# First products of a mixture of experts in float32 from the row before its layer norm, mean and root applied behind

## The chip, the cores and the metric

The kernel runs on the eight cores of one Trainium2 chip, each with its own TensorE (matrix products into the eight PSUM banks), VectorE, ScalarE, GpSimd and SyncE (DMA issue). The cores do not talk to each other. The metric is the device time of the slowest core in microseconds.

## The reference

Four sequences of 256 tokens, 256 channels. Stage one is a selective state space model over a context, gated by the normalised input; stage two a mixture of 32 experts of 96 units each, the best eight per token. Cut to what matters:

```python
# stage one: x [4, 256, 256]
state = state * exp(dt * A) + (dt * u) * B        # 16 states per channel, 256 steps
y = (state * C).sum(states) + D * u
x = x + tanh(g_xattn) * y * silu(layernorm(x))
# stage two
xn = layernorm(x)
w = softmax of the 8 largest of (xn @ gate_w.T), zero elsewhere
h = silu(xn @ w_gate) * (xn @ w_up) * w
x = x + tanh(g_ffn) * (h @ w_down)
```

## The kernel before, in words

Each core computes 128 tokens (T) of one sequence, in two halves of 128 channels (H = 2, index h or k). The program of each engine is written out by hand, with semaphores; an engine runs its list strictly in order.

**Front.** Projection, convolution, SiLU, the time step dt and its product du with u. For the 16 states, taken in pairs (STEPS = 8 pairs): pair 0 is scanned over all 256 tokens (full_decay, cut, full_drive, full_scan); for pairs 1 to 7 the effect of the earlier 128 tokens is put in as a start state. For a pair s, TensorE makes exponents (L951, fp32 matmuls of 256 columns), ScalarE takes hist_decay (L513), GpSimd multiplies by du (leave_both, L370), TensorE makes the start state (states, L966, fp32 matmuls of one column, four per pair) and adds it to the drive that VectorE wrote (L732); ScalarE makes own_decay (L519), VectorE scans (L744) and multiplies by the row of C (L753), and TensorE adds the products, transposed, into Y (add_products, L976), with token on the partition.

**Join.** VectorE multiplies Y by the transposed gate szT (L780), adds x (L783) and takes the statistics (L785, L787); ScalarE takes logarithm and exponential for the root of the variance (L603, L605); VectorE normalises (L790); TensorE transposes xn (L1043); ScalarE and VectorE split it in two fp16 parts xhi and xlo (L609, L794 to L800). Meanwhile TensorE runs fillers (keep_awake, L855: 512 columns of zeros; keep_pace, L862).

**Experts.** The 3072 units are cut in 8 chunks of 3 blocks of 128 units. gate(c) and up(c) (product_of, L1076 and L1083) are split products: high weight times xhi, low weight times xhi, high weight times xlo, each fp16, 18 matmuls of 128 columns. Weights come in fp32 by DMA into wgu and wd, ScalarE copies the fp16 high part (split_high, L530; split_high_half, L536; split_high_down, L547) and GpSimd subtracts for the low part (split_low, L379; split_low_half, L387; split_low_down, L392). The parts live in slots of tiles that the front has finished with. Behind the products: silu(c) on ScalarE (L619), the product with the routing weight and with up on VectorE (weighted, L825, L829), and a split of h (hidden_high L625 on ScalarE, L840 on VectorE) for down(c) (L1110, nine fp16 matmuls of 256 columns); for chunks 0 and 1 (WHOLE = 2) down is plain fp32 (L1100, three matmuls). PSUM holds three gate banks and three up banks in turn, so gate(c) waits for silu(c - 3) and up(c) for h of c - 3. Order on TensorE: gate 0, up 0, gate 1, up 1, routing, then gate(c + 2), up(c + 2), down(c), at the end two downs. Routing (L803 to L819) is a chain of small VectorE instructions.

An fp32 matmul stands in the trace as two records.

Of the kernel before, what the change touches and what calls it, by code (L numbers as in the profile page):

```python
# [43 lines left out]
WHOLE = 2  # L44

FILL_START, FILL_CONV, FILL_DT, FILL_STEP, FILL_NORM = 8, 2, 1, 4, 2
# [13 lines left out]
def build(nc, first, small, eye, later, dt_w, sel, xz, xr, w_gu, w_dn, out):  # L60
    with ExitStack() as stack:
# [13 lines left out]
        xrs = sb("xrs", [P, DI])  # L75
# [21 lines left out]
        szT = sb("szT", [P, DI])  # L97
# [7 lines left out]
        softplus = sb("softplus", [P, max(3 * H * (L + 1), 4 * CU + DI)])  # L105
# [19 lines left out]
        def slot(c):  # L125
            flat = (early[:, :], ET[:, :, :, :, :].rearrange("p s h k d -> p (s h k d)"),
                    X[:, :, :, :].rearrange("p n h t -> p (n h t)"))[max(0, c // 2 - 1)]
            i = c if c < 4 else c % 2
            return flat[:, i * 2 * H * CU:(i + 1) * 2 * H * CU].bitcast(F16).rearrange(
                "p (a w k c) -> p a w k c", a=2, w=2, k=H)  # L130
# [14 lines left out]
        xnT = sb("xnT", [P, H, T])  # L145
# [11 lines left out]
        hh = softplus[:, 2 * CU:4 * CU].rearrange("p (c u) -> p c u", c=2)  # L157
        hT = sb("hT", [P, 2, 2, CU], F16)

        ob = softplus[:, 4 * CU:4 * CU + DI]  # L160
# [32 lines left out]
        pszT = ps[:, 3, 0:DI]  # L193
# [16 lines left out]
        yz = ps[:, 3, 0:DI]  # L210
# [6 lines left out]
        def pxT(k):  # L217
            return ps[:, (4, 6)[k], 0:T]
# [4 lines left out]
        def U(c):  # L223
            return ps[:, SUMS + c % SUMS, 0:CU]

        weT = ps[:, 6, 0:T]
# [17 lines left out]
        zn_ready, ez_done, ez_log, z_sigmoid, sz_ready, szT_psum, szT_ready = (  # L244
            sem("zn_ready"), sem("ez_done"), sem("ez_log"), sem("z_sigmoid"), sem("sz_ready"),
            sem("szT_psum"), sem("szT_ready"))
# [22 lines left out]
        xnT_psum, xnT_kept, lg_ready, lg_kept, mx8_ready, nmx_ready, rep_ready, mask_ready = (  # L269
            sem("xnT_psum"), sem("xnT_kept"), sem("lg_ready"), sem("lg_kept"), sem("mx8_ready"), sem("nmx_ready"),  # L270
# [37 lines left out]
        def _(pool):  # L308
            nc.gpsimd.memset(zeros[:, :], 0.0).then_inc(zeros_set, 1)  # L309
            nc.gpsimd.memset(ev[:, :, L:].rearrange("p h o -> p (h o)"), 0.0).then_inc(ev_zero, 1)  # L310
            nc.gpsimd.memset(eps[:, :], EPS).then_inc(eps_set, 1)

# [62 lines left out]
            def split_low(c, w):  # L375

                pool.wait_ge(high_done, 2 * c + w + 1)
# [6 lines left out]
            def split_low_half(c, w, k):  # L384

                pool.wait_ge(high_done, 2 * c + w + 1)
# [3 lines left out]
            def split_low_down(c):  # L390
                pool.wait_ge(high_down, c - WHOLE + 1)
# [13 lines left out]
            split_low_half(0, 0, 1)  # L405
            leave_both(4)
            split_low_half(0, 1, 0)
            split_low_half(0, 1, 1)
            leave_both(5)
            split_low_half(1, 0, 0)  # L410
            leave_both(6)
            split_low_half(1, 0, 1)
            split_low_half(1, 1, 0)
# [8 lines left out]
            split_low(6, 0)  # L422
            split_low(6, 1)
            split_low_down(2)
            split_low_down(3)
            split_low_down(4)
            split_low(7, 0)
            split_low(7, 1)
            for c in range(5, CHUNKS):
                split_low_down(c)  # L430

        @block.scalar
        def _(act):
# [66 lines left out]
            full_decay(1, 0)  # L500
            act.wait_ge(tail_psum, 1)
# [3 lines left out]
            full_decay(1, 1)  # L505
# [17 lines left out]
            def split_high(c):  # L523

                act.wait_ge(gu_in[c], 16)
                if c in (4, 5):
                    act.wait_ge(S_ready, STEPS - 1)
                elif c >= 6:
                    act.wait_ge(y_added, STEPS)
# [4 lines left out]
            def split_high_half(c, w):  # L534
                act.wait_ge(gu_in[c], 16)
                nc.scalar.activation(slot(c)[:, 0, w, :, :].rearrange("p k c -> p (k c)"),  # L536
# [20 lines left out]
            split_high_half(0, 0)  # L557
            hist_decay(3)
            own_decay(4)
            own_decay(5)  # L560
            split_high_half(0, 1)
            hist_decay(4)
            own_decay(6)
            own_decay(7)
            split_high_half(1, 0)
            hist_decay(5)
            own_decay(8)
            own_decay(9)
            split_high_half(1, 1)
            hist_decay(6)  # L570
            own_decay(10)
            own_decay(11)
            act.wait_ge(z_minus, 1)
# [11 lines left out]
            hist_decay(7)  # L585
            own_decay(12)
            own_decay(13)
            act.wait_ge(ez_done, 1)
# [17 lines left out]
            split_high_down(WHOLE)  # L606
# [3 lines left out]
            nc.scalar.activation(xnT[:, 0, :], pxT(0), ACT.Copy).then_inc(xnT_kept, 1)  # L610
            split_high(5)
            act.wait_ge(nmx_ready, 1)
            nc.scalar.activation(ex[:, :], lg[:, :], ACT.Exp, bias=nmx[:, 0:1]).then_inc(ex_ready, 1)

            def silu(c):
                act.wait_ge(g_ready, c + 1)
                if c >= 2:
                    act.wait_ge(h_done, c - 1)
                nc.scalar.activation(sg[:, c % 2, :], G(c), ACT.Silu).then_inc(silu_done, 1)  # L619

            def hidden_high(c):
                act.wait_ge(h_done, c + 1)
                if c >= WHOLE + 2:
# [559 lines left out]
```

## Time and profile before

| | |
|---|---|
| median of 3 runs | 72.04 us (72.03 to 72.08) |
| the profiled execution's own time | 72.08 us |
| span of its slowest core (core 4) | 70.3 us |
| spans of the other cores | 69.5 to 70.2 us |
| granted TensorE clock, mean of a core | 0.997 to 1.000 |
| DMA | 10.65 MB, over by 37 us but for the output |

The span goes from the first to the last instruction of a core; the time holds about 1.8 us around it. The profile shows when each instruction ran and, from semaphores, what ended an engine's idle time. The chain of waits goes from the last instruction back to what released it. Instructions on VectorE, ScalarE and GpSimd overlap their neighbours by some tens of nanoseconds, so that the start-to-start distance is below the duration shown.

### The profile page before, as it was taken

Reading aid. Unit: us, or ns where it says so; the run is one execution under the profiler, and the core shown is the slowest. Engines: PE = TensorE matmul, PEld = TensorE weight load, DVE = VectorE, ACT = ScalarE, POOL = GpSimd, SP = SyncE. Lnnn points to the kernel's source line nnn. Section 1 sums busy time; section 2 is a strip of 40 time slices with the busy share of each in tenths; the row PEclk is TensorE's granted clock in tenths of the full one; section 3 lists DMA queues with packets and bytes.
Section 4 is the critical chain, followed back from the end, with each engine's and each line's share of the span. In section 5 each row is a group of like instructions: output and inputs, shape, how many; then the busy total and the mean of one; then the engine's idle time right before and its main releaser. Section 6 shows DMA issues by size and latency. Waiting matters only on the chain.

```text
span 70.2 us, 1694 instructions; the slowest of 8 cores (69.5 to 70.3 us)
## 1 busy us (share of the span) xinstructions
PE 64.3 (92%) x605; PEld 53.3 (76%) x607; DVE 46.2 (66%) x90; ACT 51.5 (73%) x112; POOL 58.3 (83%) x67
## 2 busy tenths in 40 slices
PE   4999889869999999999999969999999999999930
PEld 1368458546898999999895229999899999999820
DVE  4118993897969999999996565539553538264720
ACT  3367489888999699999999987995084956574200
POOL 2039995789999999999679999999999999999200
PEclk9999999999999999999999999999999999999999
DMA  0989999999989999999820000000000000000002
GB/s 2 217 142 243 279 343 294 350 340 329 299 305 393 335 361 336 301 319 348 327 104 0 0 0 0 0 9 0 0 0 0 9 0 0 0 0 9 0 0 75
DMA packets 2584, 10.65 MB, mean 152 GB/s; under 512 B 520, under 2 KB 1032, under 8 KB 2320
## 3 DMA queue, kind: packets, MB, share of 16 engines
q1 hardware_dynamic: 2432, 10.52, 47.1%
q8 instruction: 5, 0.08, 0.5%
q10 hardware_dynamic: 144, 0.02, 0.2%
q14 instruction: 3, 0.02, 0.1%
HBM read 10.41 MB, written 0.13 MB: 150 GB/s over the span
## 4 chain that ended last, share of the span: by engine, by line
PE 55%; ACT 29%; DVE 8%; issue 4%; POOL 0%; ACTq 0%; DVEq 0%; POOLq 0%
PE ps L1076 15%; ACT dA L519 8%; PE ps L1110 8%; PE ps L1083 8%; PE ps L855 6%; PE ps L951 4%; PE ps L1100 4%; ACT early L536 3%; PE ps L966 3%; ACT ET L513 2%; DVE ch L664 2%; DVE ch L668 2%; ACT ET L530 2%; ACT early L530 2%; ACT L451 2%
## 5 line engine op out<-in xcount | busy, mean ns | idle before, releaser
L328 POOL TENSOR_TENSOR diagA<-ident,Aneg 128x256 f32<-128x256 f32 x14 | 8.2, 612 | 3.6 <-DVE Aneg L656 3.6
L825 DVE TENSOR_TENSOR softplus<-softplus,ps 128x384 f32<-128x384 f32 x8 | 4.4, 552 | 8.8 <-ACT softplus L619 7.1
L855 PE MATMUL ps<-zeros 128*128 128x512 bf16 x24 | 8.4, 464 | 1.1 <-POOL zeros L309 0.9
L519 ACT ACTIVATE dA<-dt,Aneg 128x127 f32<-128x127 f32 x28 | 8.9, 395 | 0.0
L744 DVE TENSOR_TENSOR_SCAN X<-dA,ps 128x512 f32<-128x512 f32 x7 | 8.5, 1216 | 0.5 <-PE ps L966 0.5
L619 ACT ACTIVATE softplus<-ps 128x384 f32<-128x384 f32 x8 | 3.8, 491 | 6.6 <-PE ps L1083 6.5
L370 POOL TENSOR_TENSOR ET<-ET,duT 128x512 f32<-128x512 f32 x6 | 7.6, 1275 | 0.1
L387 POOL TENSOR_TENSOR early<-wgu,early 128x384 f16<-128x384 f32 x8 | 7.2, 916 | 0.0
L966 PEld LDWEIGHTS ps<-Bh,ET 128*128 128x128 f32 x56 | 6.9, 192 | 0.2 <-issue 0.2
L1076 PE MATMUL ps<-xhi,early 128*128 128x128 f16 x96 | 6.7, 219 | 0.3 <-ACT xhi L609 0.3
L966 PE MATMUL ps<-Bh,ET 128*128 128x1 f32 x56 | 6.9, 244 | 0.0
L379 POOL TENSOR_TENSOR early<-wgu,early 128x768 f16<-128x768 f32 x4 | 6.5, 1646 | 0.4 <-ACT early L536 0.4
L951 PE MATMUL ps<-diagA,tail 128*128 128x256 f32 x24 | 6.5, 395 | 0.0
L379 POOL TENSOR_TENSOR X<-wgu,X 128x768 f16<-128x768 f32 x4 | 6.5, 1650 | 0.0
L379 POOL TENSOR_TENSOR ET<-wgu,ET 128x768 f16<-128x768 f32 x4 | 6.5, 1658 | 0.0
L1076 PEld LDWEIGHTS ps<-xhi,early 128*128 128x128 f16 x96 | 5.8, 98 | 0.7 <-issue 0.6
L855 PEld LDWEIGHTS ps<-zeros 128*128 128x128 bf16 x26 | 2.5, 114 | 4.7 <-issue 1.7
L732 DVE TENSOR_TENSOR ps<-du,ps 128x512 f32<-128x512 f32 x7 | 4.8, 692 | 0.7
L392 POOL TENSOR_TENSOR diagA<-wd,diagA 128x768 f16<-128x768 f32 x3 | 5.0, 1652 | 0.1
L976 PE MATMUL ps<-ident,X 128*128 128x128 f32 x32 | 5.0, 277 | 0.0
L753 DVE TENSOR_TENSOR X<-X,ps 128x512 f32<-128x512 f32 (+1 forms) x8 | 4.9, 617 | 0.2
L392 POOL TENSOR_TENSOR dA<-wd,dA 128x768 f16<-128x768 f32 x3 | 5.0, 1651 | 0.0
(158 smaller groups left out, 165.0 us busy)
## 6 DMA issues: line engine op xcount, KB each, us to landing
wgu<-w_gu SPq DMA_DIRECT2D x8, 768.0 KB, 17.6
wd<-w_dn SPq DMA_DIRECT2D x2, 1536.0 KB, 19.5
pk<-first SPq DMA_DIRECT2D x1, 257.5 KB, 3.1
xzs<-xz SPq DMA_DIRECT2D x1, 256.0 KB, 4.5
pk<-later SPq DMA_DIRECT2D x1, 193.0 KB, 5.1
xrs<-xr SPq DMA_DIRECT2D x1, 128.0 KB, 15.7
out<-softplus SPq DMA_DIRECT2D x1, 128.0 KB, 1.9
ident<-eye SPq DMA_DIRECT2D x1, 64.0 KB, 3.0
```

The costliest lines, as they stand in the source:

```text
L328: nc.gpsimd.tensor_tensor(diagA[:, h, i:i + PAIR, :], ident[:, :].unsqueeze(1).to_broadcast([P, PAIR, P]), Aneg[:, h * NS + PAIR * s:h * N ...
L370: nc.gpsimd.tensor_tensor(ET[:, s - 1, :, :, :], ET[:, s - 1, :, :, :], duT[:, :].rearrange("p (h d) -> p h d", h=H).unsqueeze(2).to_broad ...
L379: nc.gpsimd.tensor_tensor(lo.rearrange("p k c -> p (k c)"), wgu[:, c, w, :, :].rearrange("p k c -> p (k c)"), hi.rearrange("p k c -> p (k ...
L387: nc.gpsimd.tensor_tensor(slot(c)[:, 1, w, k, :], wgu[:, c, w, k, :], slot(c)[:, 0, w, k, :], ALU.subtract).then_inc((low_gate, low_up)[w], 1)
L392: nc.gpsimd.tensor_tensor(wd_parts(c)[:, 1, :, :], wd[:, c * CM:(c + 1) * CM, :], wd_parts(c)[:, 0, :, :], ALU.subtract).then_inc(low_down, 1)
L519: ins = nc.scalar.activation(dA[:, n - PAIR, h, 1:], dt[:, h, T + 1:], ACT.Exp, scale=Aneg[:, h * NS + n:h * NS + n + 1])
L744: nc.vector.tensor_tensor_scan(X[:, n, :, :].rearrange("p k h t -> p (k h t)"), dA[:, n, :, :].rearrange("p k h t -> p (k h t)"), drives(s ...
L855: ins = mm(ps[:, bank, :], zeros[:, :].to_broadcast([P, P]), zeros[:, :].to_broadcast([P, 512]), start=True, stop=True, skip_group_check=True)
L951: return mm(args(s)[:, h * PAIR * P:(h + 1) * PAIR * P], tail[:, h, :], diagA[:, h, i:i + PAIR, :].rearrange("p k d -> p (k d)"), start=Tr ...
L966: ins = mm(drives(s)[:, j * T:j * T + 1], ET[:, s - 1, h, k, :], Bh[:, n:n + 1], start=False, stop=True, skip_group_check=True)
L1076: mm(bank[:, units], part[:, a, w, k, units], xhi[:, k, :], start=(k == 0 and a == 0 and i == 0), stop=False, skip_group_check=True)
L1083: ins = mm(bank[:, units], part[:, 0, w, k, units], xlo[:, k, :], start=False, stop=(k == 0), skip_group_check=True)
```

## The change

1. The join is turned. The last two pairs' products are added with channel on the partition: Y of the first six is copied by ScalarE (Yt), transposed and added (turned, last_added); the last pair's multiplication is cut by half h. Gate and residual are applied to the turned sum (xr arrives turned), giving xpT; it is transposed once for the statistics (xp). The transposes of sz and xn's fp32 copy go, and the fillers from `add_products(STEPS - 1)` on.
2. gate(0), up(0) and gate(1) are fp32 products of the raw weights with xpT (whole_half). A column of ones is appended where weight sums are wanted, so 129 columns. Mean and root come behind: minus the sums of the weights (weight_sums, ScalarE) times the mean row (centre, three VectorE instructions per product), gate times the root row (scale); up(0) takes the root through the routing weight (weTR).
3. Logits come from xpT too; `gsum`, minus the sums of the gate weights, is made near the start, and one VectorE instruction adds mean times gsum.
4. The high and low parts of chunk 0 and of the gate of chunk 1 go; all eight downs are split now. The order of copies on ScalarE and GpSimd moves accordingly.
5. states(1) moves ahead of exponents(3), the second full_decay(1, .) ahead of tail, own_decay ahead of hist_decay, diagonal(7, .) behind leave_first. down(c) goes between gate(c + 3) and up(c + 3).

```diff
@@ gpsimd
-            diagonal(7, 0)
             pool.wait_ge(duT_kept, 1)
             leave_first()
-            diagonal(7, 1)
+            diagonals(7)
             leave_both(2)
-            split_low_half(0, 0, 0)
+            split_low_half(1, 1, 0)
...
-            split_low_half(1, 1, 1)
-            for c in range(2, 6):
+            split_low_half(3, 0, 1)
+            split_low_down(0)
+            split_low(3, 1)
+            split_low_down(1)
+            for c in range(4, CHUNKS):
                 split_low(c, 0)
                 split_low(c, 1)
...
+                split_low_down(c - 2)
+            split_low_down(CHUNKS - 2)
+            split_low_down(CHUNKS - 1)
@@ scalar
             full_decay(1, 0)
+            full_decay(1, 1)
             act.wait_ge(tail_psum, 1)
...
-            full_decay(1, 1)
             cut(1)
...
             own_decay(14)
             own_decay(15)
-            split_high_half(2, 0)
-            split_high_half(2, 1)
-            act.wait_ge(tg_ready, 1)
-            act.wait_ge(szT_psum, 1)
-            nc.scalar.activation(szT[:, :], pszT, ACT.Identity, scale=tg[:, 0:1]).then_inc(szT_ready, 1)
-            split_high(3)
+            split_high_down(0)
+            split_high_half(3, 1)
+            act.wait_ge(y_added, STEPS - 2)
+            nc.scalar.activation(Yt[:, :], Y, ACT.Copy).then_inc(Y_kept, 1)
+            split_high_down(1)
             split_high(4)
-
+            split_high_down(2)
+
+            act.wait_ge(x_stats, 1)
+            nc.scalar.activation(x2[:, :], xp, ACT.Copy).then_inc(x2_kept, 1)
             act.wait_ge(x_mean, 1)
...
+            split_high_half(5, 0)
+            act.wait_ge(nmx_ready, 1)
+            act.wait_ge(lg_kept, 1)
+            act.wait_ge(x_rstd, 1)
+            nc.scalar.activation(ex[:, :], lg[:, :], ACT.Exp, scale=rs2[:, 0:1], bias=nmx[:, 0:1]).then_inc(ex_ready, 1)
...
+            act.wait_ge(row_psum, 1)
+            nc.scalar.activation(row[:, :, :].rearrange("p a t -> p (a t)"), prow, ACT.Copy).then_inc(row_kept, 1)
+            weight_sums(0, 0)
             act.wait_ge(xnT_psum, 1)
             nc.scalar.activation(xhi[:, 0, :], pxT(0), ACT.Copy).then_inc(xhi0_ready, 1)
+            act.wait_ge(xnT_psum, 2)
+            nc.scalar.activation(xhi[:, 1, :], pxT(1), ACT.Copy).then_inc(xhi1_ready, 1)
+            weight_sums(0, 1)
+            nc.scalar.preload_act_table_set("silu_and_others")
+            weight_sums(1, 0)
...
             silu(0)
+            split_high_half(5, 1)
+            split_high_down(3)
+            hidden_high(0)
+            split_high_half(6, 0)
             silu(1)
             silu(2)
+            split_high_half(6, 1)
+            hidden_high(1)
             silu(3)
@@ vector
+            for h in range(H):
+                dve.wait_ge(YT_ready, h + 1)
+                nc.vector.scalar_tensor_tensor(YT(h), YT(h), tg[:, 0:1], sz[:, h, :], ALU.mult, ALU.mult).then_inc(yz_ready, 1)
+                dve.wait_ge(yz_ready, h + 1)
+                nc.vector.tensor_tensor(xpT[:, h, 0:T], YT(h), xrs[:, h, :], ALU.add).then_inc(xp_ready, 1)
...
+            centre(0, 0)
+            for k, came in enumerate((xhi0_ready, xhi1_ready)):
+                dve.wait_ge(came, 1)
+                nc.vector.tensor_tensor(xlo[:, k, :], pxT(k), xhi[:, k, :], ALU.subtract).then_inc(xlo_ready, 1)
+            scale(0)
...
+            routed_gate(0)
+            centre(0, 1)
+            hidden(0)
+            centre(1, 0)
+            hidden_low(0)
+            scale(1)
+            routed_gate(1)
+            hidden(1)
+            for c in range(2, CHUNKS):
+                routed_gate(c)
+                hidden_low(c - 1)
+                hidden(c)
+            hidden_low(CHUNKS - 1)
@@ tensor
             both_exponents(2)
             b_rows(1)
+            states(1)
             both_exponents(3)
-            states(1)
...
+            def turned():
+
+                s = STEPS - 2
+                pe.wait_ge(driven, STEPS - 1)
+                pe.wait_ge(prod_done, s + 1)
+                for k in range(PAIR):
+                    for h in range(H):
+                        mm(YT(h), ident[:, :], X[:, PAIR * (s - 1) + k, h, :], start=(k == 0), stop=True,
+                           skip_group_check=True)
+                pe.wait_ge(Y_kept, 1)
...
+            whole_half(0, 0, 0, g_ready)
+            for k in range(H):
+                pe.wait_ge(xp_ready, k + 1)
+                ins = nc.tensor.transpose(xp[:, k * P:(k + 1) * P], xpT[:, k, 0:T], ident[:, :])
+            ins.then_inc(xpT_psum, 1)
+            for k in range(H):
+                ins = mm(LG, xpT[:, k, 0:T], c2("gate", k * E, E), start=(k == 0), stop=(k == H - 1))
+            ins.then_inc(lg_ready, 1)
+            whole_half(0, 0, 1, g_ready)
+            whole_half(0, 1, 0, up_ready)
+            pe.wait_ge(x_mean, 1)
+            pe.wait_ge(x_rstd, 1)
+            nc.tensor.transpose(prow[:, 0:T], mv2[:, 0:1].to_broadcast([P, P]), ident[:, :])
+            nc.tensor.transpose(prow[:, T:], rs2[:, 0:1].to_broadcast([P, P]), ident[:, :]).then_inc(row_psum, 1)
+            whole_half(0, 1, 1, up_ready)
             pe.wait_ge(xn_ready, 1)
             for k in range(H):
                 nc.tensor.transpose(pxT(k), xn[:, k * P:(k + 1) * P], ident[:, :]).then_inc(xnT_psum, 1)
...
+            whole_half(1, 0, 0, g_ready)
+            whole_half(1, 0, 1, g_ready)
...
+            up(1)
+            routing()
+            gate(2)
+            up(2)
+            for c in range(3, CHUNKS):
                 gate(c)
+                down(c - 3)
                 up(c)
-            routing()
...
+            for c in range(CHUNKS - 3, CHUNKS):
                 down(c)
```

## Rows read from the trace of the kernel before

**Rows 1.** The page: busy time of each engine, share of the span.

```profile
PE 64.3 (92%) x605; PEld 53.3 (76%) x607; DVE 46.2 (66%) x90; ACT 51.5 (73%) x112; POOL 58.3 (83%) x67
```

**Rows 2.** The chain in order of time: start us, us, what.

```profile
20.94 0.45 PE ps L1006 x4
...
24.22 1.16 ACT dA L519 x4
...
41.91 0.83 PE ps L1076 x12
42.74 0.42 PE ps L1048 x4
...
43.50 0.67 PE ps L1076 x12
44.17 0.34 PE ps L1083 x6
...
48.75 1.35 PE ps L1100 x6
...
55.47 0.98 PE ps L1110 x9
...
64.45 2.96 PE ps L1110 x27
```

**Rows 3.** ScalarE's timeline from 35 to 46 us: start us, us, what.

```profile
35.33 1.56 ACT L536 ACTIVATE early<-wgu 128x768 f16<-128x768 f32 x2
...
40.22 0.20 ACT L605 ACTIVATE rs<-lv 128x1 f32<-128x1 f32 x1
...
44.06 1.28 ACT L619 ACT_TABLE_LOAD   x1
45.35 0.87 ACT L619 ACTIVATE softplus<-ps 128x384 f32<-128x384 f32 x2
```

**Rows 4.** VectorE's timeline from the last scan on.

```profile
35.62 1.22 DVE L744 TENSOR_TENSOR_SCAN X<-dA,ps 128x512 f32<-128x512 f32 x1
...
36.94 0.75 DVE L753 TENSOR_TENSOR X<-X,ps 128x256 f32<-128x256 f32 x2
38.22 0.43 DVE L780 TENSOR_TENSOR ps<-ps,szT 128x256 f32<-128x256 f32 x1 [0.53 <-PE ps L976]
```

**Rows 5.** Windows: stretch, length, busy us (instructions) of each engine, TensorE's clock, DMA.

```profile
30.00:35.00 5.00, 5.00 (x44) 4.59 (x43) 4.78 (x6) 4.94 (x16) 4.41 (x5) 1.00 0.95 327
...
65.00:71.00 6.00, 2.40 (x22) 1.89 (x20) 1.73 (x4) 0.49 (x1) 0.42 (x1) 0.93 0.06 22
```

**Rows 6.** Timelines of the single engines ahead of and in the scans.

```profile
17.39 1.22 DVE L721 TENSOR_TENSOR_SCAN X<-dA,ps 128x512 f32<-128x512 f32 x1 [0.46 <-ACT dA L489]
...
19.41 0.62 POOL L328 TENSOR_TENSOR diagA<-ident,Aneg 128x256 f32<-128x256 f32 x1
...
19.86 0.95 PE L966 MATMUL ps<-Bh,ET 128*128 128x1 f32 x8
...
20.94 1.22 DVE L744 TENSOR_TENSOR_SCAN X<-dA,ps 128x512 f32<-128x512 f32 x1 [0.55 <-PE ps L966]
...
23.63 0.60 ACT L513 ACTIVATE ET<-ps 128x512 f32<-128x512 f32 x1 [0.71 <-PE ps L951]
...
34.07 1.01 PE L966 MATMUL ps<-Bh,ET 128*128 128x1 f32 x8
```

**Rows 7.** VectorE's timeline, the two instructions that make xlo.

```profile
42.00 0.28 DVE L797 TENSOR_TENSOR xlo<-ps,xhi 128x128 f16<-128x128 f32 x1
42.20 0.28 DVE L800 TENSOR_TENSOR xlo<-ps,xhi 128x128 f16<-128x128 f32 x1
```

**Rows 8.** GpSimd's timeline, and the landing of wd's two transfers.

```profile
49.12 3.26 POOL L379 TENSOR_TENSOR X<-wgu,X 128x768 f16<-128x768 f32 x2
...
63.77 1.64 POOL L392 TENSOR_TENSOR dA<-wd,dA 128x768 f16<-128x768 f32 x1
...
DMA to landing us min/median/max: 15.4/19.7/24.0
```

More of the change, by code:

```diff
@@ L43 @@
 SUMS = 3
[L44 to L46 removed]
+WIDE = T + 1
+FILL_START, FILL_CONV, FILL_DT, FILL_STEP = 8, 2, 1, 4
 def columns(parts):
@@ L96, in build @@
         sz = sb("sz", [P, H, T])
-        szT = sb("szT", [P, DI])
+        Yt = sb("Yt", [P, DI])
+        xpT = sb("xpT", [P, H, WIDE])
+        minus_one = sb("minus_one", [P, 1])
+        gsum = sb("gsum", [P, E])
+        wsum = sb("wsum", [P, 3, CM])
+        row = sb("row", [P, 2, T])
         ones = sb("ones", [P, L])
@@ L678, in _ @@
             nc.vector.tensor_scalar(minus[:, :], mv1[:, :, 0], -1.0, None, ALU.mult).then_inc(z_minus, 1)
+            dve.wait_ge(gsum_psum, 1)
+            nc.vector.tensor_copy(gsum[:, :], pgsum).then_inc(gsum_kept, 1)
             def positive(h):
@@ L819, in _, with centre @@
                                     ALU.mult).then_inc(we_ready, 1)
-            def weighted(c):
+            def centre(c, w):
+                dve.wait_ge(row_kept, 1)
+                dve.wait_ge(wsum_kept, 2 * c + w + 1)
+                for i in range(CM):
+                    block = blocks(c, w)[:, i, :]
+                    ins = nc.vector.scalar_tensor_tensor(block, row[:, 0, :], wsum[:, 2 * c + w, i:i + 1], block,
+                                                         ALU.mult, ALU.add)
+                ins.then_inc(centred, 1)
@@ new lines, in scale @@
+            def scale(c):
+                dve.wait_ge(centred, 2 * c + 1)
+                nc.vector.tensor_tensor(blocks(c, 0), blocks(c, 0), row[:, 1, :].unsqueeze(1).to_broadcast([P, CM, T]),
+                                        ALU.mult).then_inc(g_scaled, 1)
+            centre(0, 0)
+            for k, came in enumerate((xhi0_ready, xhi1_ready)):
+                dve.wait_ge(came, 1)
+                nc.vector.tensor_tensor(xlo[:, k, :], pxT(k), xhi[:, k, :], ALU.subtract).then_inc(xlo_ready, 1)
@@ L886, in _ @@
                         ins.then_inc(v_ready, 1)
+                if k == 0:
+                    pe.wait_ge(later_in, 16)
+                    pe.wait_ge(minus_set, 1)
+                    for j in range(H):
+                        ins = mm(pgsum, minus_one[:, :].to_broadcast([P, P]), c2("gate", j * E, E), start=(j == 0),
+                                 stop=(j == H - 1))
+                    ins.then_inc(gsum_psum, 1)
             keep_awake(0, 1)
@@ L978, in add_products, with last_added @@
                 ins.then_inc(y_added, 1)
+            def turned():
+                s = STEPS - 2
+                pe.wait_ge(driven, STEPS - 1)
+                pe.wait_ge(prod_done, s + 1)
+                for k in range(PAIR):
+                    for h in range(H):
+                        mm(YT(h), ident[:, :], X[:, PAIR * (s - 1) + k, h, :], start=(k == 0), stop=True,
+                           skip_group_check=True)
+                pe.wait_ge(Y_kept, 1)
+                for h in range(H):
+                    mm(YT(h), Yt[:, h * P:(h + 1) * P], ident[:, :], is_transpose=True, start=False,
+                       stop=True, skip_group_check=True)
+            def last_added(h):
+                pe.wait_ge(prod_done, STEPS + h)
+                for k in range(PAIR):
+                    ins = mm(YT(h), ident[:, :], X[:, LATE - PAIR + k, h, :], start=False, stop=True,
+                             skip_group_check=True)
+                ins.then_inc(YT_ready, 1)
             keep_awake(7, FILL_DT)
@@ L1009, in _ @@
             for s in range(1, STEPS):
+                if s == STEPS - 1:
+                    turned()
+                    continue
                 if s >= STEPS - 4:
@@ L1043, in _ @@
                 nc.tensor.transpose(pxT(k), xn[:, k * P:(k + 1) * P], ident[:, :]).then_inc(xnT_psum, 1)
-            def logits():
-                pe.wait_ge(xnT_kept, H)
-                for k in range(H):
-                    ins = mm(LG, xnT[:, k, :], c2("gate", k * E, E), start=(k == 0), stop=(k == H - 1))
-                ins.then_inc(lg_ready, 1)
+            whole_half(1, 0, 0, g_ready)
+            whole_half(1, 0, 1, g_ready)
             def gate(c):
@@ L1077, in product_of @@
                                start=(k == 0 and a == 0 and i == 0), stop=False, skip_group_check=True)
-                if c == 0 and w == 0:
-                    logits()
-                for k in reversed(range(H)):
-                    pe.wait_ge(xlo_ready, 2 - k)
+                for k in range(H):
+                    pe.wait_ge(xlo_ready, k + 1)
                     for units in blocks:
-                        ins = mm(bank[:, units], part[:, 0, w, k, units], xlo[:, k, :], start=False, stop=(k == 0),
+                        ins = mm(bank[:, units], part[:, 0, w, k, units], xlo[:, k, :], start=False, stop=(k == H - 1),
                                  skip_group_check=True)
```

266 lines of the change are left out of this document (124 added, 142 removed).

## The prediction

> **What bounds the kernel now.** I read the page's busy shares first, then the chain of waits backwards from the end, then each engine's timeline around the joints of that chain. TensorE is busy for 92% of the span and GpSimd for 83% [rows 1]; a share does not say which wait ends last, the chain does. From 41.91 us to 67.41 us the chain is TensorE alone, instruction on instruction [rows 2]. It adds up: sixteen split products of eighteen fp16 matmuls (0.67 + 0.34 = 1.01 us each, 16.1 us), the logits 0.42, two plain down products of 1.35, six split ones of 0.98, and about 0.4 us for the first product's start and the routing, 25.5 us together. So in the second half a microsecond is won only by starting TensorE sooner or by giving it less.
>
> What holds the start at 41.91? The last scan begins at 35.62 and ends near 36.83; two multiplications, TensorE's additions, gating, residual and statistics follow on VectorE. Meanwhile ScalarE copies high parts without an idle moment up to the logarithm; the root is there at 40.42, and normalisation, two transposes and the fp16 copy follow [rows 3, 4]. From the last scan's end to the first product it is 5.1 us.
>
> Ahead of the scans TensorE and VectorE share the bound. VectorE runs a round of 2.55 us per step, but TensorE in 30 to 35 us is also busy all 5.00 of 5.00 us [rows 5], fillers included: a queue without holes.
>
> **Part 1, the reordering ahead of the scans.** The second full decay goes ahead of the tail copies, into a gap of 0.4 us in which ScalarE waits, so that the cut is ready near 16.95 and not 17.36. The second full scan, which VectorE had waited 0.46 us for, starts that much earlier, and drive 2 ends near 19.95. states(1) goes ahead of exponents(3) (0.92 us): it can start at 19.1 and not 20.02, and scan 1, which waited 0.55 us for it, starts near 20.05 and not 20.94 [rows 6]. Its input from GpSimd is in time: the diagonal that is moved behind leave_first frees GpSimd at 17.3, and two instructions of 0.7 us end by 19.1. In exchange both diagonals (0.6 us each) now stand ahead of leave_both(2), which ends near 21.5 and not 21.25, so states(2) slips by 0.1 us. VectorE's lead of 0.85 us does not survive: from states(2) on, TensorE's queue has the same instructions as before without a hole, its states(7) still starts at 34.07 + 0.1, and the scan follows the start of its states by 1.08 us (19.86 to 20.94). The last scan so starts at about 35.2: **0.4 us won, 0.45 lost to TensorE's queue**. ScalarE's decays (1.16 us for four) now stand ahead of the exponential of the history in each step [rows 2]; without the wait of 0.71 us at 23.63 [rows 6] it keeps pace: exponential 7 ends near 32.6, GpSimd's leave_both(7) near 33.9, just ahead of 34.1. This is the thinnest cover here; each 0.1 us missed there is 0.1 us at the end. It has the two gsum matmuls too (near 9.1 us, 0.36 to 0.45 us), which fill TensorE's gap before the second half of u; what is left over lies under ScalarE's table load.
>
> **Part 2, from the last scan to the first product.** Scan ends 36.4. The last products are cut by half (h) and take 0.42 us for the first; TensorE adds in the other orientation, each fp32 matmul of 128 columns at 0.225 us (the two of diagD, four records, in 0.45) [rows 2]. The turned part (four such, 0.9 us, then two transposes of 0.11) starts at 35.45 and waits for ScalarE's copy of Y. ScalarE reaches it near 36.1 (it leads by 0.7 us after dropping its wait; the two copies before it are those of [rows 3], 0.74 each), done 36.55. last_added(0) runs 36.85 to 37.35. VectorE's gating and residual on 128 x 128: 0.28 us each by the xlo rows [rows 7], 0.43 by the 128 x 256 gating of now [rows 4]; I take 0.28, which is the same shape, plus 0.05 of signalling: xpT half 0 is there at 38.05. **The first product starts at 38.1 and not 41.91.** It needs neither mean nor root.
>
> **Part 3, TensorE's work from there.** Three of the sixteen products become fp32: 18 matmuls of 129 columns. The nearest rows are the 256-column fp32 matmul, 0.45 us (1.35/3), and the one-column one, 0.25 us (1.01/4), which weight loading sets. So a block costs between 0.225 and 0.25; I take 0.228, by the diagD rows, 4.1 us together, 4.5 at the other end. Six transposes (xpT, mean and root rows, xn) 0.66, logits 0.42, thirteen split products 13.1, routing 0.11, eight split downs 7.85: 26.2 us, 0.7 more than now. The page "FP8 and Floating Point Precision" of the Trainium skill (section "TensorE Precision Notes") says that true fp32 makes 4 passes through the array; an estimate by it is 4 x 129 columns at 2.4 GHz, 0.215 us a block, 3.9 us for the 18, so plain products cost more than three-pass split ones, which speaks against the change; the row's 0.45 for 256 columns agrees.
>
> **Part 4, what follows the raw products.** xpT half 1 is there at 38.7, xp in PSUM at 39.15, statistics at 39.65 and 39.83. ScalarE has the same ten high copies ahead of the root (five halves, chunk 4, three of wd against six halves and two chunks), arrives at 39.4, copies x2 (0.39), logarithm and exponential: root at 40.6. The row transposes stand behind (0,1,0), at 40.85, so it is hidden; xn ends 41.2, its transposes run at 41.75, (1,0) to 43.4. ScalarE needs until 42.75 for half of chunk 5, ex, the rows, one set of weight sums and both xhi; VectorE the routing until 42.7, centre(0,0) until 43.5 (three pieces at 0.2 us of pitch, by the two xlo rows), xlo until 43.95. up(1) starts at 43.4 and meets its xlo in time: 44.4.
> Then comes the tight chain: scale(0) 44.5, silu(0) 45.05 (the table, 1.28 us, is loaded by 44.3), routed gate 45.6, centre(0,1) 46.35, hidden(0) 46.9, ScalarE's hT 47.4, centre(1,0) 47.65, hidden_low(0) 48.2. TensorE has routing, gate 2, up 2, gate 3 to do until 47.5, so down(0) meets its input to 0.1 us; down(1) waits 0.3 us for hT (50.95). I put 0.5 us in all, zero to 1.5 as bounds. 38.1 + 26.2 + 0.5 = 64.8 us for TensorE's end, against 67.41.
> GpSimd loses one of its eighteen full low parts (17 x 1.61 = 27.4 us from 35.5): free near 62.9. I went through its waits for high parts, and each comes before it is asked for. down(7) asks at 63.8: GpSimd is hidden by 0.9 us. Its last row now, 65.41, is hidden by 1.0 [rows 8]. wd is read from 34.6 on; the landing of its first half took 15.4 us from an issue before 6 us [rows 8].
> The tail (VectorE's output, then the write) is the same.
>
> **Sum.** -0.4 (scans) - 3.4 (rest of the earlier start) + 0.7 (work) + 0.5 (waits) = -2.6 us. The profiled run took 72.08 us (70.3 of span, 1.8 around it), 0.04 above the median of 72.04; that difference is nothing here. 69.5 us.
>
> **Rivals.**
> A, the centring chain ends last (0.27): VectorE's nine new pieces cost 0.28 + 0.05 each rather than 0.2, and each wait adds a little, so that hT of chunks 0 and 1 comes 1 to 1.5 us late and down(0) and down(1) hold up TensorE. For: the chain above has no slack, and VectorE is in order with six pieces between silu(0) and hidden_low(0). Against: the xlo rows overlap. 70.6 us.
> B, GpSimd becomes the end (0.08): if TensorE meets no wait, down(7) waits for the last low part, 62.9 + 0.98 = 63.9. 68.6 us.
> C, slower than before (0.08): fillers (L855) now bridge 38 to 41 us, and the granted clock stays 1.00; it is 0.93 only in the stretch where work ends, behind 65 us [rows 5]. The change drops them, and small turned matmuls and waits take their place. If TensorE falls to 1.2 GHz there, every microsecond so spent is half lost; the gain of 2.6 is gone after 5.2 us at the low level, and with 7 us of it the time is 73.0. Against: the queue is nearly full from 35.5 on.
> D, nothing to be seen (0.03): the earlier start is paid back by the ring of banks (silu of c - 3, hT_low of c - 2): 72.0 us.
> E, a pause behind the table load (0.01): the load now stands on the chain to silu(0). Today it starts at 44.06 with 1.28 us, and the silu behind it starts at 45.35 [rows 3]: no pause. Were there one as long as the load itself, hT of chunk 0 would come 1.3 us later: 70.8. The page "ScalarE: Activation LUTs" of the Trainium skill ("What ACT_TABLE_LOAD costs") adds a drain of about 1380 ns to the load's 1283; the load's length agrees with the row, the drain does not show in it, and by the rule E would be the forecast.
>
> My forecast has 0.53. The range is 68.8 to 70.9: it holds the forecast, nearly all of A and E and half of B. This kernel's measurement can tell about 0.2% (0.14 us) from no change: faster 0.89, within it 0.03, slower 0.08.
>
> **What would show it.** The first fp32 product near 38.1; the last scan near 35.2; states(7) still near 34.1; 18 fp32 blocks in about 4.1 us; down(0) near 47.5 with under 0.3 us of wait; GpSimd's last low part ahead of the last down by about 0.9; granted clock 1.00 throughout. I am wrong if the clock row falls between 36 and 50 us, if TensorE shows waits of over a microsecond for hT, or if leave_both(7) ends behind 34.1.

## The result, and the profile after

The changed kernel takes 70.77 us (median, 70.74 to 70.95) against 72.06 for the kernel before on the same chip: a ratio of 0.9826, with an interval of 0.9808 to 0.9844. It is faster, by 1.3 us, half of the 2.6 that I forecast. The profiled execution took 70.74 us with a span of 69.0, so the two profiles can be laid on each other: TensorE ends at 66.11 us and not at 67.41 [rows 2]. Executions in which one die is over 1% longer than the other at a lower clock, or that are over 1.5% above the fastest, do not enter a ratio; only the kernel whose first products wait has such ones.

The chain of waits of the changed kernel in order of time (start us, us, what); line numbers are now those of the changed kernel, L1060 is states, L1151 the fp32 halves (half a product, one of the two halves of channels), L870 centre, L1205 and L1210 the split products, L1227 down:

```profile
34.48 0.86 PE ps L1060 x8
...
35.42 1.23 DVE X L783
...
36.75 0.43 DVE X L801
...
37.23 0.73 PE ps L1092 x4
...
38.09 0.37 DVE ps L829
...
38.48 0.30 DVE xpT L831
38.78 0.14 issue
38.92 0.91 PE ps L1151 x6
...
40.41 1.42 PE ps L1151 x12
...
44.28 0.67 PE ps L1205 x12
...
46.32 0.88 DVE ps L870 x3
...
47.79 0.67 DVE ps L870 x3
...
51.46 0.50 ACT hT L659
...
52.01 1.16 PE ps L1227 x9
53.17 0.67 PE ps L1205 x12
...
63.15 2.96 PE ps L1227 x27
```

From 53.17 us on it is TensorE alone, as before. Between 45.28 and 52 the chain leaves TensorE: it runs through centre, hidden, the scaling, silu and hT of chunk 1. The first product starts at 38.92, 3.0 us sooner than the 41.91 of [rows 2]; TensorE ends 1.3 sooner.

TensorE's timeline shows how long the first two downs hold it up (L1205 are a split product's first twelve records, L1210 its last six; the down stands between them):

```profile
47.92 0.50 PE L1210 MATMUL ps<-xlo,early 128*128 128x128 f16 x6
...
49.51 0.83 PE L1205 MATMUL ps<-xhi,early 128*128 128x128 f16 x12
...
51.18 0.50 PE L1210 MATMUL ps<-xlo,early 128*128 128x128 f16 x6
...
53.01 0.83 PE L1205 MATMUL ps<-xhi,early 128*128 128x128 f16 x12
```

Around a down that waits for nothing, as down(2), the two starts are 1.32 us apart. Here they are 1.59 apart around down(0) and 1.83 around down(1): waits of 0.27 and 0.51 us, 0.78 together.

The timelines of GpSimd and ScalarE, and two windows (columns as in [rows 5]):

```profile
55.50 3.25 POOL L398 TENSOR_TENSOR X<-wgu,X 128x768 f16<-128x768 f32 x2 [0.64 <-ACT X L543]
...
61.92 1.64 POOL L411 TENSOR_TENSOR dA<-wd,dA 128x768 f16<-128x768 f32 x1
```

```profile
43.39 1.28 ACT L643 ACT_TABLE_LOAD   x1
44.69 0.17 ACT L633 ACTIVATE wsum<-ps 128x3 f32<-128x3 f32 x1
```

```profile
38.00:40.00 2.00, 1.47 (x14) 1.31 (x13) 1.21 (x4) 1.69 (x2) 2.00 (x2) 1.00 0.00 0
...
48.00:50.00 2.00, 1.96 (x26) 1.55 (x24) 1.58 (x5) 1.46 (x3) 2.00 (x3) 1.00 0.00 0
```

GpSimd waits once, 0.64 us for the high part of chunk 7, and ends at 63.56 us; the last down starts at 64.95, so it is hidden by 1.4 us. The instruction behind the table load starts when the record ends. The granted clock is 1.00 in both windows, although the fillers of the join are gone.

### The profile page after: what moved, and what is told of

It is laid out like the page before. It is cut to its first block, busy times and chain, and to the rows that moved or that the text cites. A ratio compares the mean times of both kernels' runs of the same rounds, so it can differ in the third digit from the quotient of the medians.

```text
span 69.0 us, 1698 instructions; the slowest of 8 cores (68.2 to 69.0 us)
## 1 busy us (share of the span) xinstructions
PE 63.1 (91%) x589; PEld 54.9 (80%) x590; DVE 51.2 (74%) x106; ACT 52.6 (76%) x120; POOL 56.6 (82%) x68
## 4 chain that ended last, share of the span: by engine, by line
PE 60%; DVE 17%; ACT 8%; issue 6%; POOL 5%; DVEq 0%; ACTq 0%; POOLq 0%
PE ps L1227 10%; PE ps L1205 8%; PE ps L1060 7%; PE ps L1151 6%; PE ps L941 6%; PE ps L1045 5%; PE ps L1210 4%; PE ps L1070 3%; DVE ps L870 2%; DVE ch L700 2%; POOL ET L381 2%; DVE ch L704 2%; PE ps L948 2%; ACT L466 2%; POOL ET L389 2%
## 5 line engine op out<-in xcount | busy, mean ns | idle before, releaser
L1060 PE MATMUL ps<-Bh,ET 128*128 128x1 f32 x56 | 7.0, 245 | 0.2 <-POOL ET L389 0.2
L1060 PEld LDWEIGHTS ps<-Bh,ET 128*128 128x128 f32 x56 | 6.8, 191 | 0.4 <-issue 0.3
L911 DVE TENSOR_TENSOR hT<-ps,hT 128x384 f16<-128x384 f32 x8 | 4.5, 557 | 3.2 <-ACT hT L659 3.1
L941 PE MATMUL ps<-zeros 128*128 128x512 bf16 x15 | 5.9, 514 | 0.9 <-POOL zeros L326 0.9
L411 POOL TENSOR_TENSOR diagA<-wd,diagA 128x768 f16<-128x768 f32 x4 | 6.6, 1654 | 0.0
L411 POOL TENSOR_TENSOR dA<-wd,dA 128x768 f16<-128x768 f32 x4 | 6.6, 1650 | 0.0
L659 ACT ACTIVATE hT<-ps 128x384 f16<-128x384 f32 x8 | 3.9, 489 | 3.0 <-PE ps L1227 2.0
L1205 PE MATMUL ps<-xhi,early 128*128 128x128 f16 x84 | 5.8, 219 | 0.0
L1151 PE MATMUL ps<-xpT,wgu 128*128 128x129 f32 x36 | 4.8, 279 | 0.5 <-DVE xpT L831 0.5
L1205 PEld LDWEIGHTS ps<-xhi,early 128*128 128x128 f16 x84 | 5.2, 98 | 0.1
L1227 PE MATMUL ps<-dA,hT 128*128 128x256 f16 x36 | 4.6, 273 | 0.3 <-ACT hT L659 0.3
L398 POOL TENSOR_TENSOR early<-wgu,early 128x768 f16<-128x768 f32 x3 | 4.9, 1649 | 0.0
```

What stands on the lines that cost most here:

```text
L398: nc.gpsimd.tensor_tensor(lo.rearrange("p k c -> p (k c)"), wgu[:, c, w, :, :].rearrange("p k c -> p (k c)"), hi.rearrange("p k c -> p (k ...
L411: nc.gpsimd.tensor_tensor(wd_parts(c)[:, 1, :, :], wd[:, c * CM:(c + 1) * CM, :], wd_parts(c)[:, 0, :, :], ALU.subtract).then_inc(low_down, 1)
L941: ins = mm(ps[:, bank, :], zeros[:, :].to_broadcast([P, P]), zeros[:, :].to_broadcast([P, 512]), start=True, stop=True, skip_group_check=True)
L1060: ins = mm(drives(s)[:, j * T:j * T + 1], ET[:, s - 1, h, k, :], Bh[:, n:n + 1], start=False, stop=True, skip_group_check=True)
L1151: ins = mm(bank[:, i * WIDE:(i + 1) * WIDE], wgu[:, c, w, k, i * P:(i + 1) * P], xpT[:, k, :], start=(k == i == 0), stop=(k == H - 1), ski ...
L1205: mm(bank[:, units], part[:, a, w, k, units], xhi[:, k, :], start=(k == 0 and a == 0 and i == 0), stop=False, skip_group_check=True)
```

## The experiments

Each ratio is to the kernel before on the same chip; the changed kernel has 0.9826. Records of different profiles start up to 0.6 us apart; ScalarE's copy dtT, which nothing here touches, gives the shift (14.84 us in both kernels' profiles).

**The front moves undone.**

```diff
+            diagonal(7, 0)
             pool.wait_ge(duT_kept, 1)
             leave_first()
-            diagonals(7)
+            diagonal(7, 1)
...
+            both_exponents(3)
             states(1)
-            both_exponents(3)
```

Besides, full_decay(1, 1) goes behind the tail copies again.

> The changed kernel with three moves ahead of the scans undone: states(1) again behind exponents(3), the second full decay again behind the tail copies, one diagonal again ahead of leave_first. Theory (the front moves are worth little, because TensorE's queue decides when states(7) starts): last scan near 35.6 us instead of 35.42, time 0.1 to 0.3 us above the changed kernel, about 71.0 us. Rival (the front moves are what the change gains): the last scan is over 0.6 us later and the time is 71.4 us or more.

70.94 us, ratio 0.9839 (0.9819 to 0.986). Its records are 0.20 us late (dtT at 15.04); its last scan is at 35.82, so 35.62 on the other's scale, against 35.42. The theory's numbers hold: the front moves are worth about 0.2 us, though the intervals of the two ratios overlap and it is the scan row that shows it. The rival, a last scan over 0.6 us later, is out.

**The diagonals behind leave_both(2).**

```diff
+            leave_both(2)
             diagonals(7)
-            leave_both(2)
```

> The changed kernel with GpSimd's two diagonals of pair 7 behind leave_both(2) instead of ahead of it. Theory (leave_both(2), which ended at 21.54, is what delayed states(2) and so all of TensorE's queue to the last scan): leave_both(2) starts near 19.7, states(2) near 21.35, the last scan 0.2 to 0.3 us sooner, 70.5 us. Rival (the exponential of pair 7 and leave_both(7) hold the last scan, whatever states(2) does): states(2) is sooner, the last scan is not, 70.8 us.

71.14 us, ratio 0.9859 (0.9841 to 0.9878): slower than the changed kernel, which neither side had. Timelines of GpSimd and TensorE of this run (records 0.23 us late):

```profile
20.06 1.27 POOL L389 TENSOR_TENSOR ET<-ET,duT 128x512 f32<-128x512 f32 x1 [0.66 <-ACT ET L528]
21.29 1.18 POOL L347 TENSOR_TENSOR diagA<-ident,Aneg 128x256 f32<-128x256 f32 x2
22.44 0.91 POOL L406 TENSOR_TENSOR early<-wgu,early 128x384 f16<-128x384 f32 x1
23.31 1.27 POOL L389 TENSOR_TENSOR ET<-ET,duT 128x512 f32<-128x512 f32 x1
...
33.46 1.28 POOL L389 TENSOR_TENSOR ET<-ET,duT 128x512 f32<-128x512 f32 x1
```

```profile
21.57 0.95 PE L1060 MATMUL ps<-Bh,ET 128*128 128x1 f32 x8
...
24.72 1.02 PE L1060 MATMUL ps<-Bh,ET 128*128 128x1 f32 x8 [0.38 <-POOL ET L389]
...
34.89 1.02 PE L1060 MATMUL ps<-Bh,ET 128*128 128x1 f32 x8
```

states(2) is sooner, as the theory says (21.57 - 0.23 = 21.34, against 21.68), but the last scan is not: it starts at 36.02, 35.79 without the shift, 0.37 us later than in the changed kernel. GpSimd has no more work than there. What it lost is idle time that the diagonals had filled: ahead of leave_both(2) it now waits 0.66 us for the exponential of pair 2 (first row), and the 1.2 us of diagonals follow behind. So leave_both(3) starts 0.72 us later than in the changed kernel (23.08 without the shift, against 22.36), and states(3) waits 0.38 us for it; leave_both(7) is still 0.48 us later (33.23 against 32.75), and ends at 34.74, so that states(7) starts 0.15 us behind its end, at 34.89. I had taken a cost off one wait and not looked at what it stood in the place of, nor at the next waits for the same queue.

**Centring cut down.**

```diff
-                for i in range(CM):
+                for i in range(CM if c == w == 0 else 1):
```

> The changed kernel with centre(0, 1) and centre(1, 0) reduced to the first of three blocks each; the mean is not taken off the other four blocks. Four VectorE instructions less (0.8 us) on the chain to h of chunks 0 and 1. Theory (that chain holds up down(0) and down(1) by 0.7 us together): both waits shrink to under 0.1, end 0.5 to 0.7 us sooner, 70.1 to 70.3 us, and nothing ahead of 48 us changes. Rival (the chain has no weight, TensorE's work decides): 70.7 to 70.8 us.

70.16 us, ratio 0.9725 (0.9704 to 0.9746). In the chain down(0) now follows gate(3) at once; down(1) waits 0.04 us ahead of its first record and 0.18 within:

```profile
48.57 0.98 PE ps L1227 x9
...
51.56 0.04 issue
51.60 1.16 PE ps L1227 x9
```

By the starts around the downs the two waits fall from 0.78 to 0.22 us, and the time by 0.61: that much of the changed kernel's time is this chain on VectorE.

**gate(5) ahead of down(1).**

```diff
-                gate(c)
+                if c != 5:
+                    gate(c)
+                if c == 4:
+                    gate(5)
                 down(c - 3)
```

> The changed kernel with gate(5) put ahead of down(1) on TensorE, all else the same: TensorE has 1.0 us more to do before it asks for h of chunk 1. Theory (the wait at down(1), 0.33 us before it and 0.18 in it, is lost for good because TensorE is full behind it): 0.4 to 0.5 us sooner, 70.3 us. Rival (the wait only moves to up(4) or down(2)): 70.7 us.

70.28 us, ratio 0.9753 (0.9729 to 0.9778): 0.5 us won without leaving anything out. The wait is not moved on, it is gone: down(1) follows gate(5) without a gap and takes 0.98 us.

```profile
52.90 0.98 PE ps L1227 x9
```

**Diagonals spread, with gate(5) first.**

```diff
+            diagonal(7, 0)
             pool.wait_ge(duT_kept, 1)
             leave_first()
-            diagonals(7)
...
             leave_both(5)
+            diagonal(7, 1)
...
             split_low_half(2, 1, 1)
+            leave_both(7)
             split_low_half(3, 0, 0)
-            leave_both(7)
```

> The changed kernel with gate(5) ahead of down(1) and with GpSimd's list ahead of the last scan put otherwise: diagonal(7, 0) into its idle time ahead of leave_first, diagonal(7, 1) behind leave_both(5), and the low half (3, 0, 0) behind leave_both(7). Theory (GpSimd's 1.2 us of diagonals delay whichever leave_both stands behind them, and 2 us of slack is only further on): states(2) near 21.35, no wait of states(3), the last scan 0.25 to 0.3 us sooner than in the changed kernel, and with gate(5) 70.0 us. Rival (VectorE or the exponentials hold the last scan): 70.3 us, the same as gate(5) alone.

70.49 us, ratio 0.9774 (0.9761 to 0.9787). The rival's mechanism holds, and a cost comes on top that nobody named. GpSimd and TensorE of core 0:

```profile
32.92 1.27 POOL L389 TENSOR_TENSOR ET<-ET,duT 128x512 f32<-128x512 f32 x1 [0.51 <-ACT ET L529]
```

```profile
33.70 0.39 PE L1015 MATMUL ps<-bc,selT 96*128 96x128 bf16 x4
34.33 1.02 PE L1061 MATMUL ps<-Bh,ET 128*128 128x1 f32 x8 [0.24 <-POOL ET L389]
```

states(2) starts at 21.34 and states(3) does not wait, as the theory says, but the last scan starts at 35.46, where the changed kernel has 35.42: GpSimd is free 0.5 us before the exponential of pair 7, and that one now holds the last scan. And in core 2, the slowest, TensorE's clock fell behind this hole:

```profile
32.00:34.00 2.00, 1.74 (x18) 1.50 (x18) 1.90 (x3) 1.97 (x7) 1.68 (x2) 1.00 1.01 356
34.00:36.00 2.00, 2.00 (x14) 2.00 (x15) 1.40 (x2) 1.56 (x3) 2.00 (x4) 0.68 0.66 243
36.00:38.00 2.00, 2.00 (x12) 2.00 (x10) 0.84 (x3) 1.88 (x3) 2.00 (x3) 0.50 0.04 15
```

Its turned products took 1.71 us instead of 0.89. In three of the four executions one core shows a mean clock of 0.975, and it is the slowest; the fourth, with no such core, took 70.34 us, near the 70.28 of gate(5) alone.

**Fillers ahead of the last added products.**

```diff
+            keep_pace(3)
             for h in range(H):
                 last_added(h)
```

> The changed kernel with three 256-column fillers in TensorE's idle time ahead of the last added products (they end before those can start). The four records of last_added(0) took 0.73 us from the product's end, where I had 0.45 plus signalling. Theory (0.28 us of that is the depth of the pipeline and the load of the identity behind a wait, paid whatever ran before): still 0.73 us, 70.8 us. Rival (it is TensorE's waking from an idle stretch): 0.5 to 0.6 us, and 70.6 us.

70.78 us, ratio 0.982 (0.9806 to 0.9834). The chain of this run has the four records with 0.69 us, starting at the fillers' end at 37.63 (shift 0.36), 0.04 later than in the changed kernel; the time is the same. It is not waking. The records tell what it is: four fp32 records in a full queue start 0.11 us apart (0.45 for the four, [rows 2]) and last 0.275 us each, so the last one ends 0.16 us behind its share of the queue. And the first record behind the wait lasts 0.377 us, 0.10 more, here as in the changed kernel: its weight load starts with it, at 37.60, while in a full queue it starts 0.11 us ahead (37.17 and 37.28 in the run with the exponential first, further down).

**One state less in last_added.**

```diff
-                for k in range(PAIR):
+                for k in range(1):
```

> The changed kernel with only one of the last pair's two states added in last_added: the other state's part of y is left out. Two records less per half. Theory (everything from the last product to the first fp32 product passes to the end one for one): first product 0.2 us sooner, end 0.2 us sooner, 70.55 us. Rival (ScalarE's or GpSimd's lists catch the gain): first product sooner, time 70.75 us.

70.55 us, ratio 0.9788 (0.9776 to 0.9801). The chain's rows:

```profile
37.22 0.50 PE ps L1092 x2
...
38.69 0.91 PE ps L1151 x6
```

0.23 us less in the burst, 0.23 less at the first product, 0.22 less at the end: this stretch passes one for one.

**The first products wait for the root.**

```diff
-            whole_half(0, 0, 0, g_ready)
...
+            pe.wait_ge(x_mean, 1)
+            pe.wait_ge(x_rstd, 1)
+            whole_half(0, 0, 0, g_ready)
             whole_half(0, 0, 1, g_ready)
             whole_half(0, 1, 0, up_ready)
-            pe.wait_ge(x_mean, 1)
-            pe.wait_ge(x_rstd, 1)
```

> The changed kernel with its first three fp32 halves moved behind the wait for mean and root (the same instructions, the same join, only later). TensorE then idles from about 40.4 to 41.4 and has 2.05 us more to do behind it. Theory (the gain comes from the first products' starting ahead of the root): the rows come 2 us later, the centring chain too, 1.5 to 2.2 us slower than the changed kernel, 72.3 to 73.0 us, no better than the kernel before. Rival (the gain comes from the turned join and the order of the queues, the raw products only fill): under 1.0 us slower, up to 71.7 us.

Six executions took 73.61 to 75.09 us (median 74.35). The ratio of 1.0228 (1.0211 to 1.0246) is that of two of them, 73.74 and 73.75 us. The cores that keep their clock have spans of 69.9 to 70.5 us against 68.2 to 69.2 in the changed kernel: 1.5 us for the later start, the theory's lower end, and no gain left against the kernel before (69.5 to 70.3). The rest is TensorE's clock, which falls on some cores in every execution: those with a mean of about 0.975 have spans of 71.3 to 72.0 us, those with 0.953, in three executions only, 73.2 or 73.3. Windows of core 2, one of the latter, from the profile of an execution of 75.01 us:

```profile
38.00:40.00 2.00, 1.27 (x10) 0.91 (x8) 1.42 (x5) 1.70 (x2) 2.00 (x2) 1.00 0.00 0
40.00:42.00 2.00, 0.96 (x6) 0.88 (x6) 1.78 (x9) 1.64 (x5) 2.00 (x3) 0.59 0.00 0
42.00:44.00 2.00, 2.00 (x11) 2.00 (x11) 0.97 (x5) 0.28 (x1) 2.00 (x3) 0.50 0.00 0
```

TensorE has 0.73 us of nothing in the first window and over one in the second, and works at 1.2 GHz until behind 46 us; the 18 records of the first three halves take 4.21 us where another core of the same execution needs 2.25.

**The kernel before without its fillers in the join.**

```diff
-FILL_START, FILL_CONV, FILL_DT, FILL_STEP, FILL_NORM = 8, 2, 1, 4, 2
+FILL_START, FILL_CONV, FILL_DT, FILL_STEP, FILL_NORM = 8, 2, 1, 4, 0
```

> The kernel before the change without its ten fillers of the join (keep_awake between the last added products and xn). Nothing waits for them. Theory (as in the kernel whose first products wait, TensorE falls to 1.2 GHz on some cores once the join leaves it idle, and the raw products of the change took over what these fillers did): the granted clock shows 0.5 for 1 to 4 us behind 40 us on some cores, 73 us or more. Rival (the fall there came from the 18 fp32 products behind the idle stretch, not from the idle stretch): clock 1.00, 72.0 to 72.1 us.

74.69 us, ratio 1.0344 (1.032 to 1.0369), all eight cores of every execution with a mean clock of 0.953 or 0.976. TensorE's timeline and the windows of core 4:

```profile
41.30 0.66 PE L1043 MATMUL ps<-ident,xn 128*128 128x128 f32 x2 [3.02 <-DVE xn L790]
```

```profile
40.00:42.00 2.00, 0.66 (x2) 0.29 (x2) 0.55 (x2) 1.42 (x6) 2.00 (x2) 0.66 0.00 0
42.00:44.00 2.00, 1.80 (x15) 1.83 (x16) 0.88 (x4) 1.59 (x3) 2.00 (x2) 0.50 0.00 0
44.00:46.00 2.00, 2.00 (x20) 2.00 (x20) 1.28 (x10) 0.99 (x2) 2.00 (x3) 0.50 0.00 0
```

None of the 18 fp32 products stands there. The mean of 0.66 from 40 to 42 us, with 1.00 and 0.50 as the two levels, puts the fall near 40.6 us, while TensorE is idle until 41.30. So the idle stretch alone brings the fall. The fillers that the change removed were worth 2.6 us in their place.

**The exponential of pair 7 first.** On top of gate(5) and the spread diagonals:

```diff
+            hist_decay(7)
             own_decay(12)
             own_decay(13)
-            hist_decay(7)
...
+            keep_pace(3)
             for h in range(H):
```

> The kernel with gate(5) first and the diagonals spread, and now ScalarE's hist_decay(7) ahead of own_decay(12) and (13) instead of behind them, and three fillers ahead of the last added products against the fall of the clock that one core showed. Theory (with the diagonals spread, the last scan hangs on ScalarE's exponential 7 through leave_both(7)): exponential 7 near 30.9, leave_both(7) near 32.4, states(7) near 33.9, the last scan 0.3 to 0.4 us sooner than in the changed kernel, granted clock 1.00 on all cores, 69.9 to 70.0 us. Rival (another list, VectorE's round of 2.55 us or TensorE's fillers, holds the last scan): 70.2 to 70.3 us, as with gate(5) alone.

70.11 us, ratio 0.972 (0.9706 to 0.9735), between the two. With the shift of 0.16 taken off, the last scan starts at 35.03, 0.4 us sooner than in the changed kernel, as the theory says, and the mean clocks of all cores are 0.995 to 1.000. But TensorE waited for Yt (until 36.67 in this profile) and then had the fillers in front: the first fp32 product is at 38.71, only 0.2 sooner. This chain also has last_added(0) in a full queue, its input long there:

```profile
37.44 0.46 PE ps L1093 x4
```

The same four records on the same tiles take 0.46 us here and 0.73 where they wait for the product.

**Yt first.**

```diff
-            split_high_half(3, 1)
             act.wait_ge(y_added, STEPS - 2)
             nc.scalar.activation(Yt[:, :], Y, ACT.Copy).then_inc(Y_kept, 1)
+            split_high_half(3, 1)
...
-            keep_pace(3)
+            keep_pace(2)
```

> The kernel before this one (gate(5) first, diagonals spread, exponential 7 first) with ScalarE's copy Yt ahead of the high half (3, 1) instead of behind it, and two fillers instead of three ahead of the last added products. There TensorE waited for Yt until 36.67 us and then had the fillers in front, so that last_added(0) started 0.5 us behind its product. Theory (the join hangs on Yt once the last scan is sooner): last_added(0) starts with its product, near 36.95, first fp32 product 0.3 to 0.4 us sooner, 69.7 to 69.8 us. Rival (something behind the join catches it, GpSimd's low parts or the centring chain): 70.0 to 70.1 us.

69.96 us (69.81 to 70.04), ratio 0.9704 (0.9689 to 0.972). In the chain (shift 0.09) last_added follows its product without a wait:

```profile
36.91 0.73 PE ps L1093 x4
...
38.60 0.91 PE ps L1153 x6
```

The first product is at 38.51 without the shift, 0.20 us sooner than in the run before, TensorE's end too, the time 0.15. That is between theory and rival. The edit changed two things, and no run parts them: one filler is 0.11 us (three took 0.33 in the run before), so by this estimate the copy's move brought about 0.1 us. This is the fastest version of the study, and it leaves nothing out. Against the changed kernel it gains 1.2 points of ratio, of which gate(5) alone brings 0.7.

## Why the prediction was right in direction and wrong in size

Of the 2.61 us that TensorE's end was to come sooner, 1.30 came. The missing 1.31 lies in four terms of my sum, to 0.05 us. One line of the kernel before's chain bears on the second of them, the two matmuls of tail behind their wait for dtT:

```profile
15.26 0.71 PE ps L983 x4
```

- **Last scan: 35.2 forecast, 35.42 measured, 0.22.** The mechanism (TensorE's queue decides, VectorE's lead is lost) held, and the undone front moves give 0.2 us, where I had 0.4. leave_both(2) ended at 21.54, as forecast, but states(2) began at 21.68 and not 21.5, because the hand-over from GpSimd to TensorE took 0.14 us. TensorE carried that to the end of its queue: states(7) began at 34.31 in its timeline, where I had 34.17. leave_both(7), the thinnest cover, ended at 34.02 and held.
- **From the last scan's end to the first product: 1.7 forecast, 2.26 measured, 0.56. This is the step that failed.** I priced last_added(0), a burst of four fp32 records, at its distance in a full queue, 0.45 us, plus 0.05. Behind a wait it takes 0.73 us until VectorE may read it. The chain of the kernel before has a burst of the same size behind a wait, at 0.71 us (the line above); I took my price from the diagD records, which stand in a full queue. The gating instruction, with two tensors and a scalar, took 0.36 us and not 0.28: the row I called nearest has the same shape, but is another operation. Two of the hand-overs, TensorE to VectorE and VectorE to the first fp32 product, cost 0.14 and not 0.05. In order: product 0.52, hand-over 0.05, burst 0.73, 0.14, gating 0.37, residual 0.32, 0.14. The run with fewer records shows that the stretch passes to the end one for one; the run with fillers ahead of the burst shows that idleness has no part in it, and the run with the exponential first that the same burst takes 0.46 us when it need not wait.
- **TensorE's work: 26.2 forecast, 26.41 measured, 0.21.** Measured is what lies between the first product's start and TensorE's end (27.19 us) less the waits; the runs with centring cut and with gate(5) first give 26.41 too. The eighteen fp32 blocks took 4.17 us from start to start, as forecast (4.1). What I dropped is the last record's length beyond its share of the queue, 0.16 us, which the old sum carried in its 0.4.
- **Waits: 0.5 forecast, 0.78 measured, 0.28.** I had 0.1 at down(0) and 0.3 at down(1) and a little on top; it was 0.27 and 0.51. Rival A named this chain, and its pieces did cost more than my 0.2 us (0.35 each, about 0.25 apart), but it asked for 1.1 us more of waits than I had and 0.28 came. Its 70.6 us is near the measured time by luck: most of the miss lies ahead of the first product, where A had nothing. By the same luck the measured time lies within the range, whose upper part was there for A and E.

GpSimd stayed hidden (1.4 us, not 0.9), so B did not come in; one of its waits for a high part, which I had all put at nothing, took 0.64 us (chunk 7). D did not either: from 53.17 us on TensorE waits for nothing. C's clock fall did not come, and the kernel whose first products wait and the kernel before without fillers show why it was nearer than I thought: the same idle stretch that I held for covered brings it on as soon as the early products are taken away. The raw products have two effects that I had only as one: they start TensorE's work sooner (1.5 us by the run that delays them), and they keep its clock, which costs about 1.5 or 3 us more on the cores that lose it. E: the table load has no pause behind it (43.39 + 1.28, next instruction at 44.69). "ScalarE: Activation LUTs" of the Trainium skill ("What ACT_TABLE_LOAD costs") has a drain of about 1380 ns there; this trace again shows none, and the measurement decides.

What stays open: how the fall of the clock picks its cores. It struck one core in three of four executions of the spread diagonals, other cores and numbers of them in each execution of the delayed products, and none in the four of the changed kernel (0.995 to 1.000).

## What to carry to other kernels

A short burst on TensorE behind a wait is priced from a row that stands behind a wait too (0.69 to 0.73 us for four fp32 records), never from the distance in a full queue (0.45), and a hand-over to or from TensorE gets up to the measured 0.14 us. Where fillers are to go, ask what will hold the clock in their place, and look for the emptiest microseconds of the new order. Before an instruction on an in-order engine is moved, look at what its place was worth: the diagonals had filled a wait of 0.66 us, and moved behind it they made everything later on that queue 0.5 to 0.7 us late, at the next wait and at the last.

## What the runs showed of the hardware

In the run with the diagonals spread, a hole of 0.26 us between busy stretches (TensorE busy 1.74 of 2 us) was followed on one core by 1.2 GHz for over 3 us, while the other seven cores of the same execution, with the same program, kept 2.4 GHz. In the kernel before without fillers, 3.0 us of idle brought all eight cores down, to a mean of 0.953 or 0.976. Two fp32 matmuls of 128 columns took 0.69 to 0.73 us in the chain behind a wait, with fillers ahead of the wait or without, and 0.45 to 0.46 in a full queue.
